# Slot stage of a GNN and mixture-of-experts kernel: gates per expert in each row, four places for rows, a split down product and an earlier register load

## The chip, the cores and the metric

One Trainium2 chip, one of its cores. The time is device microseconds of one execution of the whole program. The kernel is written in Bass: each engine (TensorE, VectorE, ScalarE, GpSimd, SyncE) has its own instruction list, and all order between engines is by semaphores that the code waits on.

## The reference

Input x has 2048 rows of 256, adj is a 2048 x 2048 0/1 matrix. Two layers, each added to its input after a layer norm:

```
x = x + relu( [n @ W_self + b_self, (mask @ n / deg) @ W_nb + b_nb] @ W_comb + b_comb )     n = layernorm(x), mask = adj > 0
h = layernorm(x)
top_v, top_i = top_k(softmax(h @ gate_w + gate_b), 2);   top_w = softmax(top_v)
x = x + sum over the 8 experts e of  top_w of e (0 if not chosen) * ( relu(h @ w1[e] + b1[e]) @ w2[e] + b2[e] )
```

w1 is 8 x 256 x 1024, w2 is 8 x 1024 x 256, all float32.

## The kernel before, in words

The first 250 us compute the first layer in 16 blocks of 128 rows, the routing in four groups of four blocks, and split every expert weight into a high and a low half-precision part (W1H, W1L, and W2S with both). In the routing, VectorE writes each row's data for later into `hrow`: 256 words of the row (high and low halves) and, behind them, `meta`, four words with two gate numbers, the first expert and the token number. GpSimd scatters each row twice, once for each chosen expert, to `hslots` in DRAM, ordered by expert.

Then comes the **slot stage**, which the change is about. It has R = 39 tiles of 128 slots, each tile of one expert, which is found at run time in `tile_expert` and read into a register of each engine. For tile t:

- SyncE copies the expert's W1H (512 KB) from one place of SBUF to another, `w1h_now[u]` with u = t % 2 (the profile calls it XH<-W1H), and loads the tile's 128 rows from `hslots` into `xg` (maskT<-hslots). Its loop body for tile t: register load, wait until the up products of tile t-2 are done (`s_mm1[1]`), copy the weights of tile t; then wait, and load the rows of tile t+2.
- TensorE transposes the rows of tile t+1 (line 1046) in the middle of tile t's step. Its step for tile t has eight pieces, c = 0 to 7: six up products of 128 columns for tile t (lines 1060 to 1062) and the down products for tile t-1 (lines 1071, 1072; 512 and 256 columns). The down products wait for the low half of the hidden rows (line 889) at c = 0 and c = 4. The transposes come after piece 3. Ahead of piece 7 TensorE waits for the weights of tile t+1.
- ScalarE applies relu, scale and bias (line 537), in two halves of a tile, VectorE splits the result into high and low (lines 887, 889), for each half.
- After both halves of tile t, VectorE runs `rows_out(t-1)`: with the expert's number in a register (line 857) it combines the low product and the bias (860), copies the turned rows of tile t+2 (845), adds the high product (866), computes the gate and the destination of the rows of tile t+2 (850, 852, 854), and multiplies by the gate (874), which gives the finished rows in `yg` (the profile's XL) and raises `s_yg`.
- GpSimd copies the destinations to `dst_now` (434) and adds the finished rows to the output in DRAM by an indirect DMA (441), each after the one before has landed.

The loops are written by `slot_steps`: two tiles ahead of a hardware loop, then rounds of four tiles (six on TensorE), then the rest. Where SyncE's wait stands:

```
wait(sp, s_wsel, t + 1)
wait(sp, s_xgT, t + 1)
load_rows(t + 2, u)
```

## Time and profile before

| | |
|---|---|
| median of 3 runs | 522.83 us (520.53 to 524.96) |
| the profiled execution's own time | 521.17 us |
| its span, first to last instruction | 519.2 us |
| mean granted TensorE clock | 0.885 of 2.4 GHz |
| busy: TensorE, VectorE, ScalarE, GpSimd | 72%, 64%, 42%, 29% of the span |

The slot stage begins with the first row load at 258.4 us and ends with the last scatter at 510.1 us. A row of a timeline has the start, the duration, the engine, the line, the operation, and in brackets the idle time ahead of it and what ended that. PE is TensorE, PEld its weight loads, DVE VectorE, SPq the queue of SyncE.

### The profile page before, as it was taken

Reading aid. Unit: us, or ns where it says so; the run is one execution under the profiler, and the core shown is the slowest. Engines: PE = TensorE matmul, PEld = TensorE weight load, DVE = VectorE, ACT = ScalarE, POOL = GpSimd, SP = SyncE. Lnnn points to the kernel's source line nnn. Section 1 sums busy time; section 2 is a strip of 40 time slices with the busy share of each in tenths; the row PEclk is TensorE's granted clock in tenths of the full one; section 3 lists DMA queues with packets and bytes.
Section 4 is the critical chain, followed back from the end, with each engine's and each line's share of the span. In section 5 each row is a group of like instructions: output and inputs, shape, how many; then the busy total and the mean of one; then the engine's idle time right before and its main releaser. Section 6 shows DMA issues by size and latency. Waiting matters only on the chain.

```text
span 519.2 us, 12772 instructions
## 1 busy us (share of the span) xinstructions
PE 373.5 (72%) x3770; PEld 293.1 (56%) x3771; DVE 331.2 (64%) x977; ACT 216.8 (42%) x446; POOL 151.8 (29%) x186
## 2 busy tenths in 40 slices
PE   0459986584736667432069899999999989999980
PEld 0446565574536556331057677777767767767760
DVE  1765468787467747746725667666666667667661
ACT  1234555444344335322125454444544545545440
POOL 3300002213611451162501333223432223323332
PEclk9969998996868678775569999999999999999995
DMA  8922028854775476270443454444444544434410
GB/s 203 326 41 42 1 42 253 219 130 147 204 237 105 143 227 176 102 265 11 167 144 115 124 134 126 113 122 122 129 128 140 135 120 118 125 115 122 155 22 0
DMA packets 41092, 69.40 MB, mean 134 GB/s; under 512 B 5028, under 2 KB 30824, under 8 KB 40936
## 3 DMA queue, kind: packets, MB, share of 16 engines
q1 hardware_dynamic: 31608, 52.19, 29.5%
q0 software_dynamic: 9456, 16.86, 17.6%
q8 instruction: 15, 0.25, 0.2%
q14 instruction: 13, 0.11, 0.1%
HBM read 45.22 MB, written 12.67 MB: 111 GB/s over the span
## 4 chain that ended last, share of the span: by engine, by line
PE 36%; DVE 19%; DMA 15%; issue 10%; POOL 8%; ACT 6%; DVEq 4%; ACTq 1%; SPq 1%; POOLq 0%
DMA w_stage<-in_L_ffn_w_dram 8%; PE bank L1071 7%; POOL hslots L411 6%; PE bank L1060 4%; PE bank L1062 4%; PE bank L1061 4%; PE bank L1072 3%; DMA out_dram<-XL,dst_now 3%; DVE W1L L634 3%; ACT W1H L496 3%; DVEq L857 3%; DMA W2S<-in_x_dram 2%; DVE w_stage L889 2%; DVE w_stage L887 2%; ACT w_stage L537 2%
## 5 line engine op out<-in xcount | busy, mean ns | idle before, releaser
L537 ACT ACTIVATE w_stage<-bank,biasA,scaleA 128x128 f32<-128x128 f32 x312 | 117.5, 457 | 131.7 <-PE bank L1062 131.7
L1060 PE MATMUL bank<-maskT,XH 128*128 128x128 f16 x624 | 122.8, 221 | 8.4 <-issue 4.8
L1071 PE MATMUL bank<-W2S,w_stage 128*128 x312 | 118.3, 380 | 13.1 <-DVE w_stage L889 12.5
L1061 PE MATMUL bank<-maskT,XH 128*128 128x128 f16 x624 | 122.6, 221 | 0.0
L1062 PE MATMUL bank<-maskT,W1L 128*128 128x128 f16 x624 | 122.4, 221 | 0.0
L441 POOL DMA_INDIRECT out_dram<-XL,dst_now x39 | 63.5, 1628 | 171.7 <-DVE XL L874 122.1
L1060 PEld LDWEIGHTS bank<-maskT,XH 128*128 128x128 f16 x624 | 61.8, 99 | 43.1 <-issue 13.0
L1072 PE MATMUL bank<-W2S,w_stage 128*128 x312 | 85.0, 273 | 0.0
L921 PE MATMUL bank<-XH,maskT 128*128 128x257 f16 x256 | 70.7, 309 | 0.7 <-DVE W2S L620 0.7
L922 PE MATMUL bank<-XL,maskT 128*128 128x256 f16 x256 | 70.3, 308 | 0.0
L1061 PEld LDWEIGHTS bank<-maskT,XH 128*128 128x128 f16 x624 | 61.8, 99 | 2.8
L1062 PEld LDWEIGHTS bank<-maskT,W1L 128*128 x624 | 61.8, 99 | 0.4
L887 DVE CAST w_stage<-w_stage 128x512 f16<-128x512 f32 x78 | 34.9, 447 | 36.6 <-ACT w_stage L537 35.4
L889 DVE TENSOR_TENSOR w_stage<-w_stage 128x512 f16<-128x512 f32 x78 | 54.0, 692 | 2.7
L411 POOL DMA_INDIRECT hslots<-hrow,dest_i x32 | 33.2, 1037 | 31.4 <-DVE dest_i L738 22.8
L1071 PEld LDWEIGHTS bank<-W2S,w_stage 128*128 128x128 f16 x312 | 30.4, 98 | 19.1 <-issue 17.4
L998 PE MATMUL bank<-ssq,ones_f 128*128 128x1 f32 x32 | 7.6, 307 | 45.8 <-ACT W1H L496 32.5
L434 POOL COPY dst_now<-tile_dst 128x1 int32 (+1 forms) x39 | 36.7, 940 | 6.1 <-DVE gate L854 6.1
L370 POOL DMA_DIRECT2D adj_rows<-in_adj_dram x16 | 9.5, 596 | 97.2 <-PE bank L909 96.9
L860 DVE SCALAR_TENSOR_TENSOR XL<-bank,scaleY,adj_rows 128x256 f32<-128x256 f32 x39 | 18.9, 483 | 23.9 <-issue 22.1
L998 PEld LDWEIGHTS bank<-ssq,ones_f 128*128 128x128 f32 x32 | 6.2, 243 | 47.5 <-ACT W1H L496 33.4
L921 PEld LDWEIGHTS bank<-XH,maskT 128*128 128x128 f16 x256 | 28.4, 111 | 8.1 <-DVE W2S L620 0.9
(190 smaller groups left out, 647.0 us busy)
## 6 DMA issues: line engine op xcount, KB each, us to landing
XH<-W1H SPq DMA_DIRECT2D x39, 512.0 KB, 3.1
w_stage<-in_L_ffn_w_dram SPq DMA_DIRECT2D x16, 1024.0 KB, 6.1
adj_rows<-in_adj_dram POOLq DMA_DIRECT2D x16, 512.0 KB, 5.6
maskT<-hslots SPq DMA_DIRECT2D x39, 130.0 KB, 2.1
W2S<-in_x_dram SPq DMA_DIRECT2D x4, 512.0 KB, 11.8
x<-in_x_dram SPq DMA_DIRECT2D x16, 128.0 KB, 5.6
out_dram<-x SPq DMA_DIRECT2D x16, 128.0 KB, 4.9
hslots<-zeros SPq DMA_DIRECT2D x9, 130.0 KB, 1.9
```

What stands on the lines that cost most here:

```text
L411: pool.indirect_dma_start(out=hslots, out_offset=AT(ap=dest_i[:, g % 2, c, i:i + 1], axis=0), in_=hrow[:, G * (g % 2) + i], in_offset=None ...
L441: pool.indirect_dma_start(out=out, out_offset=AT(ap=dst_now[:, u:u + 1], axis=0), in_=yg[:, u], in_offset=None, bounds_check=N - 1, oob_is ...
L537: ins = act.activation(act32[:, c], src, ACT.Relu, scale=scaleA[:, bass.ds(e, 1)], bias=biasA[:, bass.ds(e, 1), c:c + 1].rearrange("p a c ...
L887: dve.tensor_copy(hid_h[:, u, part], act32[:, part]).then_inc(s_hidh[half], 1)
L889: dve.tensor_tensor(hid_l[:, u, part], act32[:, part], hid_h[:, u, part], ALU.subtract).then_inc(s_hidl[half], 1)
L921: pe.matmul(agg_ps[u][:, 0:D + 1], maskT[:, u, j], XH[:, j, 0:D + 1], start=(j == 0), stop=False)
L922: ins = pe.matmul(agg_ps[u][:, 0:D], maskT[:, u, j], XL[:, j], start=False, stop=(j == NT - 1))
L1060: pe.matmul(dst, hi, xgT[:, u, kd], start=(kd == 0), stop=False)
L1061: pe.matmul(dst, hi, xgT[:, u, KD + kd], start=False, stop=False)
L1062: ins = pe.matmul(dst, lo, xgT[:, u, kd], start=False, stop=(kd == KD - 1))
L1071: pe.matmul(bank[5 + u][:], hid_h[:, u, c], both, start=(c == 0), stop=False)
L1072: ins = pe.matmul(bank[5 + u][:, 0:D], hid_l[:, u, c], hi, start=False, stop=(c == KI - 1))
```

## The change

- `meta` becomes nine words: a gate for each of the eight experts (zero where not chosen) and the token number as an integer. VectorE builds them in the routing (`gates`, `gate1`). So `gate_values` goes away, and with it its three instructions for each tile (lines 850, 852, 854); `rows_out` reads the gate from the row itself, by the expert's number.
- `xg` gets four places (RING = 4) for two. SyncE's wait ahead of the load of tile t+2 is now for `s_yg` and `s_dst` of tile t-2, from tile 2 on.
- GpSimd waits for the row load itself and adds token number and `beyond` for the destination.
- The down product with 512 columns becomes two of 256, and its low part is summed in the same 256 columns as the rest; so VectorE has one combination (860) instead of two.
- VectorE's register load for `rows_out` stands at the top of the tile's step, ahead of the split of the first half.
- TensorE's loop round has four tiles.

```diff
@@ -33,7 +33,8 @@
...
     R = (2 * N + E * (P - 1)) // P
-    ROW = D + 4
+    ROW = D + E + 1
+    RING = 4
     G = 4
@@ -139,6 +140,8 @@
...
         gate0 = sb("gate0", [P, G], F32)
+        gate1 = sb("gate1", [P, G], F32)
+        gates = sb("gates", [P, 2, G, E], F32)
         chosen = sb("chosen", [P, G, E], BF16)
@@ -175,14 +178,11 @@
...
         t_left = sb("t_left", [P, R], F32)
-        beyond = sb("beyond", [P, R], F32)
+        beyond = sb("beyond", [P, R], I32)
         tile_expert = sb("tile_expert", [P, R], I32)
...
         zeros = sb("zeros", [P, ROW], F32)
-        gate = sb("gate", [P, R], F32)
-        gsel = sb("gsel", [P, 2], F32)
-        tile_dst = sb("tile_dst", [P, R], I32)
         dst_now = sb("dst_now", [P, 2], I32)
@@ -192,8 +192,8 @@
...
         mt_flat = maskT[:].rearrange("p u j s -> p (u j s)")
-        xg = mt_flat[:, 0:4 * ROW].bitcast(F32).rearrange("p (b d) -> p b d", b=2)
-        xgT = mt_flat[:, 2080:3104].rearrange("p (b j s) -> p b j s", b=2, j=4)
+        xg = mt_flat[:, 0:2 * RING * ROW].bitcast(F32).rearrange("p (b d) -> p b d", b=RING)
+        xgT = mt_flat[:, 3072:4096].rearrange("p (b j s) -> p b j s", b=2, j=4)
         yg = XL_flat[:, 0:1024].bitcast(F32).rearrange("p (b d) -> p b d", b=2)
@@ -267,19 +267,20 @@
...
 
-        def slot_steps(eng, step, new_round=None, per_round=4, spare=0, end=R):
-            rounds = (R - 2 - spare) // per_round
+        def slot_steps(eng, step, new_round=None, spare=0):
+
+            rounds = (R - 2 - spare) // RING
             step(0, 0, 0)
...
                     new_round()
-                for j in range(per_round):
-                    step(q * per_round + (2 + j), j % 2, q * (per_round // 2) + (1 + j // 2), j == per_round - 1)
+                for j in range(RING):
+                    step(q * RING + (2 + j), (2 + j) % RING, q + (2 + j) // RING, j == RING - 1)
             if new_round:
                 new_round()
-            for t in range(2 + per_round * rounds, end):
-                step(t, t % 2, t // 2)
+            for t in range(2 + RING * rounds, R):
+                step(t, t % RING, t // RING)
 
@@ -342,23 +343,25 @@
...
 
-            def load_rows(t, u):
+            def load_rows(t, v):
                 row = sp.value_load(tile_row[0:1, bass.ds(t, 1)], min_val=0, max_val=E * REGION)
-                sp.dma_start(xg[:, u], hslots[bass.ds(row, P)]).then_inc(s_xg[u], 16)
+                sp.dma_start(xg[:, v], hslots[bass.ds(row, P)]).then_inc(s_xg[v], 16)
 
...
 
-            def step(t, u, k, last_of_round=False):
+            def step(t, v, k, last_of_round=False):
+                u = v % 2
                 e = sp.value_load(tile_expert[0:1, bass.ds(t, 1)], min_val=0, max_val=E - 1)
...
                 sp.dma_start(w1h_now[:, u], W1H[:, bass.ds(e, 1)].rearrange("p a k i -> p (a k) i")).then_inc(s_wnow[u], 16)
-
                 if is_step(t, 0, R - 3):
-                    wait(sp, s_wsel, t + 1)
-                    wait(sp, s_xgT, t + 1)
-                    load_rows(t + 2, u)
+
+                    if not isinstance(t, int) or t >= 2:
+                        wait(sp, s_yg, t - 1)
+                        wait(sp, s_dst, t - 1)
+                    load_rows(t + 2, (v + 2) % RING)
 
@@ -405,7 +408,7 @@
...
                 pool.wait_ge(s_hlo, G * (g + 1))
-                pool.wait_ge(s_meta, 4 * (g + 1))
+                pool.wait_ge(s_meta, 2 * (g + 1))
                 for i in range(G):
@@ -427,11 +430,14 @@
...
 
-            def scatter(t, u):
+            def step(t, v, k, last_of_round=False):
+
+                u = v % 2
                 pool.nop(nofuse=True)
-                wait(pool, s_wsel, t + 1)
+                wait(pool, s_xg[v], 16 * (k + 1))
                 pool.nop(nofuse=True)
-                pool.tensor_copy(dst_now[:, u:u + 1], tile_dst[:, bass.ds(t, 1)]).then_inc(s_dst, 1)
+                token_now = xg[:, v, D + E:D + E + 1].bitcast(I32)
+                pool.tensor_tensor(dst_now[:, u:u + 1], token_now, beyond[:, bass.ds(t, 1)], ALU.add).then_inc(s_dst, 1)
                 wait(pool, s_dst, t + 1)
@@ -444,10 +450,7 @@
...
                 pool.wait_ge(s_x1st[u], 16 * (NT // 2))
-
-            def step(t, u, k, last_of_round=False):
-                scatter(t, u)
-
+            pool.wait_ge(s_table, 2)
             slot_steps(pool, step, spare=1)
@@ -527,7 +530,8 @@
...
 
-            def step(t, u, k, last_of_round=False):
+            def step(t, v, k, last_of_round=False):
+                u = v % 2
                 e = act.value_load(tile_expert[0:1, bass.ds(t, 1)], min_val=0, max_val=E - 1)
@@ -721,10 +725,12 @@
...
                 wait(dve, s_scat[g % 2], 16 * 2 * G * (g // 2))
-                dve.tensor_copy(meta[:, :, 0], gate0[:]).then_inc(s_meta, 1)
-                dve.scalar_tensor_tensor(out=meta[:, :, 1], in0=ediff[:], scalar=-1.0, in1=gate0[:], op0=ALU.add, op1=ALU.mult).then_inc(s_meta, 1)
-                dve.tensor_scalar(meta[:, :, 2], first[:, 0], -1.0, float(E), ALU.mult, ALU.add).then_inc(s_meta, 1)
-                dve.tensor_copy(meta[:, :, 3], token[:, G * g:G * (g + 1)]).then_inc(s_meta, 1)
+                dve.tensor_copy(meta[:, :, E].bitcast(I32), token[:, G * g:G * (g + 1)]).then_inc(s_meta, 1)
+                dve.tensor_tensor(gates[:, 0], pick[:, 0], over_e(gate0[:]), ALU.mult).then_inc(s_gates, 1)
+                chain(dve.tensor_tensor(gate1[:], ediff[:], gate0[:], ALU.mult))
+                dve.tensor_tensor(gates[:, 1], pick[:, 1], over_e(gate1[:]), ALU.mult).then_inc(s_gates, 1)
+                dve.wait_ge(s_gates, 2 * (g + 1))
+                dve.tensor_tensor(meta[:, :, 0:E], gates[:, 0], gates[:, 1], ALU.add).then_inc(s_meta, 1)
 
@@ -844,44 +850,33 @@
...
 
-            def gate_values(t, u):
-
-                meta = xg[:, u, D:ROW]
-                dve.scalar_tensor_tensor(out=gsel[:, u:u + 1], in0=meta[:, 2:3], scalar=e_of[:, bass.ds(t, 1)],
-                                         in1=meta[:, 1:2], op0=ALU.not_equal, op1=ALU.mult).then_inc(s_gsel, 1)
-                dve.tensor_tensor(tile_dst[:, bass.ds(t, 1)], meta[:, 3:4], beyond[:, bass.ds(t, 1)], ALU.max)
-                wait(dve, s_gsel, t + 1)
-                dve.tensor_tensor(gate[:, bass.ds(t, 1)], meta[:, 0:1], gsel[:, u:u + 1], ALU.add).then_inc(s_wsel, 1)
-
-            def rows_out(t, u, next_rows=None):
-                e = dve.value_load(tile_expert[0:1, bass.ds(t, 1)], min_val=0, max_val=E - 1)
+            def rows_out(t, v, e, next_rows=None):
+                u = v % 2
                 wait(dve, s_mm2, t + 1)
                 wait(dve, s_yg, t)
-                dve.scalar_tensor_tensor(out=y32, in0=bank[5 + u][:, D:2 * D], scalar=scaleY[:, bass.ds(e, 1)],
+                dve.scalar_tensor_tensor(out=y32, in0=bank[5 + u][:, 0:D], scalar=scaleY[:, bass.ds(e, 1)],
                                          in1=b2_all[:, bass.ds(e, 1)].rearrange("p a d -> p (a d)"),
-                                         op0=ALU.mult, op1=ALU.add).then_inc(s_ylo, 1)
+                                         op0=ALU.mult, op1=ALU.add).then_inc(s_y32, 1)
                 if next_rows:
                     rows_turned(*next_rows)
-                wait(dve, s_ylo, t + 1)
-                dve.scalar_tensor_tensor(out=y32, in0=bank[5 + u][:, 0:D], scalar=scaleY[:, bass.ds(e, 1)],
-                                         in1=y32, op0=ALU.mult, op1=ALU.add).then_inc(s_y32, 1)
-                if next_rows:
-                    gate_values(*next_rows)
                 wait(dve, s_y32, t + 1)
-                wait(dve, s_wsel, t + 1)
                 if not isinstance(t, int) or t >= 2:
                     wait(dve, s_add, (t - 1) * 16)
-                dve.tensor_scalar(yg[:, u], y32, gate[:, bass.ds(t, 1)], None, ALU.mult).then_inc(s_yg, 1)
+                dve.tensor_scalar(yg[:, u], y32, xg[:, v, bass.ds(e + D, 1)], None, ALU.mult).then_inc(s_yg, 1)
+
+            def expert_of(t):
+                return dve.value_load(tile_expert[0:1, bass.ds(t, 1)], min_val=0, max_val=E - 1)
 
...
                 rows_turned(t, t)
-                gate_values(t, t)
-
-            def step(t, u, k, last_of_round=False):
+
+            def step(t, v, k, last_of_round=False):
+                u = v % 2
                 last = isinstance(t, int) and t == R - 1
+                e_last = expert_of(t - 1) if is_step(t, 1, R) else None
                 for half in range(2):
                     if last and half == 1:
-                        rows_out(t - 1, 1 - u)
+                        rows_out(t - 1, (v - 1) % RING, e_last)
                     part = slice(4 * half, 4 * half + 4)
@@ -889,14 +884,13 @@
...
                     return
-                if not isinstance(t, int) or t >= 1:
-                    rows_out(t - 1, 1 - u, (t + 2, u) if is_step(t, 0, R - 3) else None)
+                if is_step(t, 1, R):
+                    rows_out(t - 1, (v - 1) % RING, e_last, (t + 2, u) if is_step(t, 0, R - 3) else None)
                 else:
                     rows_turned(t + 2, u)
-                    gate_values(t + 2, u)
 
             slot_steps(dve, step, spare=2)
-            rows_out(R - 1, 0)
+            rows_out(R - 1, (R - 1) % RING, expert_of(R - 1))
 
@@ -1039,11 +1033,11 @@
...
 
-            def turn_rows(t, u, k):
-                wait(pe, s_xg[u], 16 * (k + 1))
+            def turn_rows(t, v, k):
+                wait(pe, s_xg[v], 16 * (k + 1))
                 wait(pe, s_xgc, t)
                 for j in range(4):
-                    ins = pe.transpose(bank[0][:, 64 * j:64 * (j + 1)].bitcast(F16), xg[:, u, j * 64:(j + 1) * 64].bitcast(F16), ident_h[:])
+                    ins = pe.transpose(bank[0][:, 64 * j:64 * (j + 1)].bitcast(F16), xg[:, v, j * 64:(j + 1) * 64].bitcast(F16), ident_h[:])
                 ins.then_inc(s_xgT, 1)
@@ -1066,9 +1060,10 @@
...
                     wait(pe, s_hidl[c // 4], t + 1)
-                both = W2S[:, bass.ds(e, 1), c].rearrange("p a d -> p (a d)")
                 hi = W2S[:, bass.ds(e, 1), c, 0:D].rearrange("p a d -> p (a d)")
-                pe.matmul(bank[5 + u][:], hid_h[:, u, c], both, start=(c == 0), stop=False)
+                lo = W2S[:, bass.ds(e, 1), c, D:2 * D].rearrange("p a d -> p (a d)")
+                pe.matmul(bank[5 + u][:, 0:D], hid_h[:, u, c], hi, start=(c == 0), stop=False)
+                pe.matmul(bank[5 + u][:, 0:D], hid_h[:, u, c], lo, start=False, stop=False)
                 ins = pe.matmul(bank[5 + u][:, 0:D], hid_l[:, u, c], hi, start=False, stop=(c == KI - 1))
@@ -1084,24 +1079,25 @@
...
 
-            def step(t, u, k, last_of_round=False):
+            def step(t, v, k, last_of_round=False):
                 nonlocal e_last, e_next
+                u = v % 2
                 e_now = expert_of(t) if e_next is None else e_next
...
                     if c == KI - 1 and is_step(t, 0, R - 2):
-                        wait(pe, s_wnow[1 - u], 16 * (k + u + 1))
+                        wait(pe, s_wnow[1 - u], 16 * (2 * k + (v + 1) // 2 + 1))
                     up(e_now, t, u, c)
...
                     if c == 3 and is_step(t, 0, R - 2):
-                        turn_rows(t + 1, 1 - u, k + u)
+                        turn_rows(t + 1, (v + 1) % RING, k + (v + 1) // RING)
                     if c == 5:
...
 
-            slot_steps(pe, step, new_round, per_round=6, spare=1)
+            slot_steps(pe, step, new_round, spare=1)
             for c in range(KI):
...
 
```

## Rows read from the trace of the kernel before

**Rows 1.** Busy time by window (us, TensorE, weight loads, VectorE, ScalarE, GpSimd; clock, DMA)
```profile
440.00:500.00 60.00, 57.25 (x692) 44.99 (x690) 41.32 (x110) 30.55 (x82) 19.73 (x20) 1.00 0.45 122
```

**Rows 2.** Timeline of TensorE: tile 2, tiles 19 to 21, tile 38
```profile
276.74 0.23 PE L1060 MATMUL bank<-maskT,XH 128*128 128x128 f16 x1 [0.99 <-issue]
...
384.41 0.28 PE L1046 MATMUL bank<-ident_h,maskT 128*128 128x128 f16 x2
...
386.29 0.38 PE L1071 MATMUL bank<-W2S,w_stage 128*128 x1
...
386.95 0.38 PE L1071 MATMUL bank<-W2S,w_stage 128*128 x1
...
387.73 0.23 PE L1060 MATMUL bank<-maskT,XH 128*128 128x128 f16 x1 [0.29 <-issue]
...
390.46 0.39 PE L1046 MATMUL bank<-ident_h,maskT 128*128 128x128 f16 x4
...
393.00 0.38 PE L1071 MATMUL bank<-W2S,w_stage 128*128 x1
...
496.88 0.23 PE L1060 MATMUL bank<-maskT,XH 128*128 128x128 f16 x1
```

**Rows 3.** Waits of TensorE from 300 to 519: us in total, times, longest
```profile
PE bank L1071 <- DVE w_stage L889: 11.2, 16, 1.1
PE bank L1060 <- issue: 3.8, 5, 1.2
```

**Rows 4.** Timeline of SyncE's queue: row loads and weight copies
```profile
386.90 0.34 SPq L347 DMA_DIRECT2D maskT<-hslots  x1
388.02 0.51 SPq L356 DMA_DIRECT2D XH<-W1H  x1
393.38 0.35 SPq L347 DMA_DIRECT2D maskT<-hslots  x1
394.98 0.50 SPq L356 DMA_DIRECT2D XH<-W1H  x1
```

**Rows 5.** Line 356, the weight copy: from issue to landing
```profile
DMA to landing us min/median/max: 2.9/3.1/4.5
```

**Rows 6.** Timeline of VectorE in the same steps
```profile
384.83 0.42 DVE L845 COPY maskT<-bank 128x512 f16<-128x512 f16 x1 [0.66 <-PE bank L1046]
385.17 0.48 DVE L866 SCALAR_TENSOR_TENSOR XL<-bank,scaleY,XL 128x256 f32<-128x256 f32 x1
...
392.38 0.16 DVE L854 TENSOR_TENSOR gate<-maskT,gsel 128x1 f32 x1
392.80 0.35 DVE L874 TENSOR_SCALAR XL<-XL,gate 128x256 f32<-128x256 f32 x1 [0.25 <-DVE gate L854]
```

**Rows 7.** Timeline of TensorE ahead of the slot stage: long idle gaps
```profile
185.51 0.58 PE L998 MATMUL bank<-ssq,ones_f 128*128 128x1 f32 x2 [4.46 <-ACT W2S L496]
...
197.92 0.45 PE L998 MATMUL bank<-ssq,ones_f 128*128 128x1 f32 x2 [3.84 <-ACT W1H L496]
...
213.69 0.61 PE L1018 MATMUL bank<-gw,hT 128*128 128x8 f32 x4 [3.15 <-ACT hT L510]
```

**Rows 8.** Busy time by window behind such gaps; the clock stands third from the end
```profile
190.00:191.00 1.00, 1.00 (x10) 0.94 (x9) 1.00 (x5) 0.00 (x0) 0.00 (x0) 0.50 1.12 225
198.00:199.00 1.00, 1.00 (x10) 1.00 (x11) 0.55 (x5) 0.21 (x1) 0.00 (x0) 0.55 0.56 127
201.00:202.00 1.00, 1.00 (x8) 0.81 (x7) 1.00 (x2) 0.00 (x0) 0.54 (x1) 0.74 1.01 354
213.00:214.00 1.00, 0.31 (x3) 0.31 (x3) 0.93 (x4) 0.94 (x3) 0.42 (x1) 1.00 1.01 414
```

**Rows 9.** The page's group of the down product's weight loads: busy us, mean ns
```profile
L1071 PEld LDWEIGHTS bank<-W2S,w_stage 128*128 128x128 f16 x312 | 30.4, 98 | 19.1 <-issue 17.4
```

**Rows 10.** Timeline of GpSimd: two scatters, the second released by the first's landing
```profile
369.54 1.68 POOL L441 DMA_INDIRECT out_dram<-XL,dst_now  x1 [3.73 <-DVE XL L874]
...
375.20 1.57 POOL L441 DMA_INDIRECT out_dram<-XL,dst_now  x1 [3.31 <-DMA out_dram<-XL,dst_now]
```

More of the change, by code:

```diff
@@ L102, in gnn_moe_kernel @@
         iota_r = sb("iota_r", [P, R], F32)
-        token = sb("token", [P, NT], F32)
+        token = sb("token", [P, NT], I32)
         minus_half = sb("minus_half", [P, NT], F32)
@@ L238, in gnn_moe_kernel @@
         s_sum, s_cnt, s_tab, s_table, s_prm, s_param, s_b2 = (sem(n) for n in ("s_sum", "s_cnt", "s_tab", "s_table", "s_prm", "s_param", "s_b2"))
-        s_xg = [sem(f"s_xg{u}") for u in range(2)]
-        s_zrow, s_zero, s_dst, s_xgT, s_xgc, s_gsel, s_wsel = (sem(n) for n in ("s_zrow", "s_zero", "s_dst", "s_xgT", "s_xgc", "s_gsel", "s_wsel"))
+        s_xg = [sem(f"s_xg{u}") for u in range(RING)]
+        s_zrow, s_zero, s_dst, s_xgT, s_xgc, s_gates = (sem(n) for n in ("s_zrow", "s_zero", "s_dst", "s_xgT", "s_xgc", "s_gates"))
         s_wnow = [sem(f"s_wnow{u}") for u in range(2)]
@@ L245, in gnn_moe_kernel @@
         s_hidl = [sem("s_hidlA"), sem("s_hidlB")]
-        s_mm2, s_ylo, s_y32, s_yg, s_add = (sem(n) for n in ("s_mm2", "s_ylo", "s_y32", "s_yg", "s_add"))
+        s_mm2, s_y32, s_yg, s_add = (sem(n) for n in ("s_mm2", "s_y32", "s_yg", "s_add"))
         x_t = x.rearrange("(t p) d -> t p d", p=P)
```

## The prediction

> **What bounds the kernel now.** I read the page first: 519.2 us of span, and in its slices TensorE stands at eight or nine tenths in slices 22 to 39. So the slot stage, some 240 of 519 us, is TensorE's. A table of windows over a stretch of it says how full it is and at which clock: in the 60 us from 440 to 500 TensorE is busy for 57.25 and the granted clock is 1.00, which is 2.4 GHz [rows 1]. Then the timeline of TensorE, step by step: tile 2's step begins at 276.74, tile 38's at 496.88, so 36 steps take 220.1 us, **6.12 us each** [rows 2]. A step is eight pieces (six products of 128 columns up, two down) of 0.66 us, from 386.29 to 386.95, and four transposes of 0.22 in all [rows 2]: 8 x 0.66 + 0.22 = 5.50 us. The other 0.6 us are two kinds of gap: the wait for the low half of the hidden rows from VectorE, 11.2 us in 16 waits over the stage, and a restart at the top of a loop round, 3.8 us in five [rows 3]. The weights of the next tile (the copy of W1H into the two halves of XH, 512 KB) are not among these waits. That they are not is what this change turns on.
>
> **How the weight copy is timed now.** SyncE's queue is one line of code after another: copy the weights of tile t, wait, load the rows of tile t+2, copy the weights of tile t+1. Its timeline shows, alternating, rows and weights: rows of tile 22 at 386.90, weights of tile 21 at 388.02, rows of 23 at 393.38, weights of 22 at 394.98 [rows 4]. The last issue to the next is 1.12 us, and 1.60 at the top of SyncE's loop round. A weight copy lands 3.1 us after its issue [rows 5], so the weights of tile 21 are there at about 391.1. TensorE waits for them ahead of the last piece of tile 20's step. That piece's down product begins at 393.00 and its up products 0.33 earlier, at 392.67 [rows 2]. The slack is 1.5 us.
>
> What released SyncE at 386.90? The wait for the gate of tile 20, written by VectorE at line 854; for the next tile that instruction ends at 392.38 + 0.16 = 392.54 and the row load follows at 393.38, 0.84 us later (wait, register load, issue) [rows 4, 6].
>
> **Part 1: SyncE waits for something else, one tile later.** After the change the load of the rows of tile t+2 waits for s_yg >= t-1, the finished rows of tile t-2. Take t = 20: it waits for the finished rows of tile 18. In the trace these are written at 392.80 and last 0.35 us [rows 6], where the gate of tile 20 was there 0.84 us ahead of 386.90, at 386.06. The four places make this wait necessary and sufficient for the rows, and nobody is in a hurry for the rows. But behind it in the same queue stands the weight copy of tile 21, which TensorE wants at 392.67. So a copy that was issued at 388.02 now stands behind an event of about 393. The code makes it a fixed chain: VectorE's rows_out(18) turns the rows of tile 21 in its middle, whose transposes TensorE issues after piece 3 of tile 20's step. From the first transpose (T) on:
> - T to the copy on VectorE: 384.41 to 384.83, 0.42 us [rows 2, 6]; it waits for TensorE there, so VectorE is ready;
> - the final multiplication takes the place of line 866, 0.34 us after the copy's start, and lasts 0.35 [rows 6];
> - to the row load 0.84, from it to the weight copy 1.12, plus 0.48 in one of four steps, 0.12 on average [rows 4];
> - landing 3.1 [rows 5], and about 0.1 to start TensorE (an estimate).
> Sum: 0.42 + 0.34 + 0.35 + 0.84 + 1.12 + 0.12 + 3.1 + 0.1 = **6.4 us from T to the last piece**. TensorE has 0.22 + 3 x 0.66 = 2.2 us of work for it. It stands still for **4.2 us in every step**. The period at full clock is 6.4 + 0.66 (last piece) + 4 x 0.66 (pieces 0 to 3 of the next step) = 9.7 us. The first weights held up are those of tile 3 (the row loads of tiles 2 and 3 wait for nothing), the last those of tile 37: 35 steps.
>
> **Part 2: the clock.** Here the cost has two ends. At 2.4 GHz throughout it is as above. But TensorE now idles 4.2 us per step, and in the middle of the trace idle gaps of that size brought the clock to 1.2 GHz: after 3.84 us of idle to 197.92 the granted clock was 0.55 in the window from 198 and rose again only in the one from 201, 0.74; after 4.46 us to 185.51 the clock was still 0.50 in the window from 190. After 3.15 us to 213.69, though, it had not fallen [rows 7, 8]. A slow clock costs where TensorE is on the path, that is the last piece and pieces 0 to 3, 5 x 0.66 = 3.3 us: at 1.2 GHz throughout 3.3 more per step; during pieces 4 to 6 it costs nothing, it only shortens the stall. The nearest row (197.92) has some 3.7 us at low clock after the restart, half of which is lost, 1.8; the 4.46 gap over 5 us, the full 2.7 to 3.3; one gap of the three nothing. I take 2.1 us per step, and keep 0 and 3.3 for the range.
>
> **Part 3: TensorE's product in two sets of 256.** Per piece 256 + 256 + 256 columns for 512 + 256: the same columns, one more matmul and weight load, 312 of each. In the window of rows 1 weight loads were busy for 45.0 us beside 57.25 us of matmuls, in 60 us: they run at the same time. I take 0; bounds: below zero nothing, as no column goes away; above, all 98 ns of a weight load [rows 9] on the path, below as a rival.
> The loop rounds of TensorE go from six tiles to four, nine for six. A top costs 3.8 / 5 = 0.8 us [rows 3], now once in four steps: 0.2 per step. It isn't hidden, since it lies between the last piece and piece 0.
> **Part 4: VectorE.** Per tile it loses three small instructions (0.16 each or a little more) and one of two 0.48-us combinations [rows 6], about 1.0 us. The register load at the top moves from behind the second half's work to ahead of the first's. All this would shorten the 11.2 us of waits of rows 3; under the new stall, VectorE waits at T anyway, so I give it 0. If the stall were not there, it would be the whole gain (rival 2).
> **Part 5: the rest.** GpSimd's destination becomes an addition for a copy, after a wait for the row load: it is queued behind the previous scatter, which ends long before in a 10-us step; 0. Rows of 1060 for 1040 bytes, 2%: 0.1. In the routing, one instruction and a wait more per group, of which only the last group is on the path: two of line 854's size [rows 6], 0.3. At the end one combination less, -0.5. The two tiles behind the last held-up one run without stall, -0.6. Together -0.7.
>
> **The sum.** Period 9.7 + 0.2 + 2.1 = 12.0 us, against 6.12: 35 x 5.9 = +206. The profiled run took 521.2 (span 519.2 and 2.0 around it): 521.2 + 206 - 0.7 = 726.5. The median of the runs lies 1.7 above the profiled run: **728 us**.
>
> **The rivals.**
> 1. **The clock stays up.** For: the gap of 3.15 us; the stall of 4.2 is not much longer, and each step brings 5.5 us of dense work. Against: both gaps nearest 4.2 were followed by a fall. Period 9.9, 35 x 3.8 = +133: **655 us**. The other end, each path piece at 1.2 GHz: 13.2, +248: 770.
> 2. **Not slower: the queue does not hold the weights up.** The mechanism would be that finished rows of tile t-2 come early enough, at the place of the wait in SyncE's queue. It decides at the time from finished rows to landed weights: 392.67 less 3.1, 0.1, 1.12 and 0.84 gives 387.5 as the latest; they are finished at 392.80 + 0.35, and the code puts them behind the transposes at 390.46 [rows 2, 4, 6]. Against it speaks all of part 1; for it only that I could misread a count by one. Then VectorE's gain counts: a step is bounded by TensorE's 5.50 and by the scatters, each of which waits for the one before: 369.54 to 375.20, 5.66 us, where the DMA released it [rows 10]. 36 x 5.66 + 9 x 0.8 = 211 against 220: **513 us**, 1.8% faster.
> 3. **The added weight loads are not hidden.** The trace has them beside matmuls, as in part 3, but not this pair, two loads of the same matrix. On the path lie five pieces: 5 x 0.098 x 35 = 17 more: **745 us**. The Trainium skill, "TensorE: Matmul & The Clock Gate", Measured speedup vs the span model, says that a weight load overlaps matmuls in flight only if it goes to another row group, which a full 128 x 128 load cannot; by that rule it would be these 17 us. The trace disagrees (45.0 beside 57.25), which is why it has a small chance.
>
> **How the numbers follow.** The forecast (stall, and a clock that falls in most steps, 695 to 775): 0.70. Rival 1 (640 to 695): 0.15. Rival 3: 0.03. A stall that is there but smaller than computed (530 to 640): 0.05. Rival 2: 0.05; within 1%: 0.02. One per cent is about what a measurement of this kernel tells from no change. Faster 0.05, same 0.02, slower 0.93. The range from 648 to 775 takes in rival 1 and the slow-clock end and leaves out less than 2 in 10.
>
> **What the changed profile would show.** Part 1: in TensorE's waits a new first row, an up product waiting for the DMA into XH, some 35 times, about 4 us each (less where the clock is low); SyncE's weight copy about 3 us behind each T; SyncE waiting for VectorE's final multiplication. Part 2: granted clock well below 1.00 in the stage; at 1.00 rival 1 is right. Part 3: pieces of 0.66 us at 1.00, tops of 0.8 us every four tiles. Part 4: VectorE's busy time down by about 1 us a tile, and no wait of TensorE for it. Wrong would be: step starts under 9 us apart, or weight copies issued ahead of the finished rows of tile t-2.

## The result: 44% slower, and where the time went

The changed kernel takes 752.0 us at the median of four runs (747.1 to 754.5), the kernel before 522.1. The ratio is 1.438, with an interval of 1.428 to 1.449. Predicted were 728, with 648 to 775 as the range. The profiled execution has a span of 752.4 us, 233.2 more than before.

TensorE's waits from 262 us on show the whole of it. (Line numbers have moved: 1054 to 1056 are the up products, 1065 to 1067 the three down products, 1040 the transposes, 851 the copy of the turned rows, 865 the final multiplication, 348 the row load, 358 the weight copy.)

```profile
PE bank L1054 <- DMA XH<-W1H: 157.7, 36, 5.5
...
PE bank L1054 <- issue: 9.5, 9, 1.1
PE bank L1065 <- DVE w_stage L884: 1.7, 2, 1.1
```

The wait for VectorE, which led in [rows 3] with 11.2 us, is down to 1.7. In its place stands a wait for the weights: 157.7 us in 36 waits, 35 in the steps that the prediction named and one of 3.45 at the start of the stage, which the kernel before has as well. SyncE's own waits say what held the copies up, with 35 times too:

```profile
SPq L347 <- DVE XL L865: 333.9, 35, 12.3
```

One round of the chain, on TensorE (start, duration, in brackets the idle time ahead and its end):

```profile
402.73 0.39 PE L1040 MATMUL bank<-ident_h,maskT 128*128 128x128 f16 x4
...
409.07 0.23 PE L1054 MATMUL bank<-maskT,XH 128*128 128x128 f16 x1 [3.97 <-DMA XH<-W1H]
...
409.63 0.42 PE L1065 MATMUL bank<-W2S,w_stage 128*128 x1
...
410.91 0.42 PE L1065 MATMUL bank<-W2S,w_stage 128*128 x1
...
413.05 0.27 PE L1065 MATMUL bank<-W2S,w_stage 128*128 x1
413.16 0.27 PE L1066 MATMUL bank<-W2S,w_stage 128*128 x1
413.27 0.27 PE L1067 MATMUL bank<-W2S,w_stage 128*128 x1
...
413.72 0.27 PE L1065 MATMUL bank<-W2S,w_stage 128*128 x1
...
414.04 0.39 PE L1040 MATMUL bank<-ident_h,maskT 128*128 128x128 f16 x4
```

on VectorE:

```profile
403.15 0.42 DVE L851 COPY maskT<-bank 128x512 f16<-128x512 f16 x1 [2.40 <-PE bank L1040]
403.50 0.34 DVE L865 TENSOR_SCALAR XL<-XL,maskT 128x256 f32<-128x256 f32 x1
```

and on SyncE's queue:

```profile
404.69 0.35 SPq L348 DMA_DIRECT2D maskT<-hslots  x1
405.85 0.50 SPq L358 DMA_DIRECT2D XH<-W1H  x1
416.12 0.35 SPq L348 DMA_DIRECT2D maskT<-hslots  x1
417.25 0.51 SPq L358 DMA_DIRECT2D XH<-W1H  x1
```

Read it downward in time: first transpose 402.73, copy 403.15, final multiplication 403.50 to 403.84, row load 404.69, weight copy 405.85, TensorE again at 409.07, next transposes at 414.04. The weight copy is issued 2.0 us behind the finished rows; in [rows 4, 6] the copy of 388.02 was issued 5 us ahead of them (392.80 + 0.35). The landing of the 39 weight copies has a median of 3.3 us, 3.1 in [rows 5]; here it counts in full, and so do the slow ones: after 13 of the 35 held-up copies TensorE starts 4.0 to 4.3 us behind the issue.

```profile
DMA to landing us min/median/max: 2.9/3.3/4.3
```

The clock, in windows of the same step (columns as in [rows 1]):

```profile
411.00:412.00 1.00, 1.00 (x10) 0.80 (x8) 0.45 (x2) 0.48 (x2) 0.00 (x0) 0.50 0.00 0
412.00:413.00 1.00, 1.00 (x13) 0.87 (x11) 1.00 (x2) 0.00 (x0) 0.00 (x0) 0.71 0.00 0
413.00:414.00 1.00, 1.00 (x16) 0.94 (x14) 0.07 (x1) 0.00 (x0) 0.00 (x0) 1.00 0.00 0
```

(The clock stands third from the end.) Behind 3.97 us of idle it is at 0.50, which is 1.2 GHz; pieces last 1.28 us (409.63 to 410.91) until it rises in the window from 412, then 0.67 (413.05 to 413.72). Over the 60 us that answer to [rows 1]:

```profile
440.00:500.00 60.00, 35.88 (x356) 30.97 (x354) 15.08 (x32) 13.56 (x36) 10.55 (x10) 0.78 0.24 65
```

From the transposes of tile 3 (287.27) to those of tile 38 (728.48) 35 periods take 441.2 us, 12.61 each; the same 35 took 214.6 before (279.43 to 493.99), 6.13 each. That is 226.6 of the 233.2. The stage began 7.7 us later in this execution (first row load at 266.1 for 258.4). That is no part of the change: in the five runs e1_swap, e3_warm, e6_latewait, e9_sp8 and e10_all8, whose code ahead of the stage is the same, it begins between 257.7 and 261.1. The last tiles give back 1 us.

The four terms of the period, as means over the 35 and with the prediction's in brackets: first transpose to row load 1.99 (0.42 + 0.34 + 0.35 + 0.84 = 1.95); row load to weight copy 1.23 (1.24); weight copy to TensorE 3.58 (3.2); TensorE to the next transposes 5.81 (3.3 + 0.2 + 2.1 = 5.6).

### The profile page after: what moved, and what is told of

Read it like the earlier page. It is cut to its first block, busy times and chain, and to the rows that moved or that the text cites. A ratio compares the mean times of both kernels' runs of the same rounds, so it can differ in the third digit from the quotient of the medians.

```text
span 752.4 us, 13507 instructions
## 1 busy us (share of the span) xinstructions
PE 451.4 (60%) x4082; PEld 377.6 (50%) x4083; DVE 299.5 (40%) x825; ACT 216.9 (29%) x446; POOL 157.1 (21%) x186
## 4 chain that ended last, share of the span: by engine, by line
PE 38%; DMA 26%; DVE 10%; issue 8%; SPq 7%; POOL 4%; ACT 3%; DVEq 2%; ACTq 0%; POOLq 0%
DMA XH<-W1H 17%; DMA w_stage<-in_L_ffn_w_dram 6%; PE bank L1054 6%; PE bank L1055 5%; PE bank L1056 5%; PE bank L1065 4%; PE bank L1066 4%; PE bank L1067 4%; POOL hslots L414 4%; SPq L347 2%; SPq L356 2%; SPq L348 2%; DVE W1L L638 2%; ACT W1H L499 2%; DMA W2S<-in_x_dram 2%
## 5 line engine op out<-in xcount | busy, mean ns | idle before, releaser
L1054 PE MATMUL bank<-maskT,XH 128*128 128x128 f16 x624 | 154.4, 261 | 167.3 <-DMA XH<-W1H 157.7
L1054 PEld LDWEIGHTS bank<-maskT,XH 128*128 128x128 f16 x624 | 74.8, 120 | 189.6 <-DMA XH<-W1H 164.0
L447 POOL DMA_INDIRECT out_dram<-XL,dst_now x39 | 74.6, 1913 | 393.2 <-DVE XL L865 382.5
L1055 PE MATMUL bank<-maskT,XH 128*128 128x128 f16 x624 | 154.7, 262 | 0.0
L1056 PE MATMUL bank<-maskT,W1L 128*128 128x128 f16 x624 | 153.7, 261 | 0.0
L882 DVE CAST w_stage<-w_stage 128x512 f16<-128x512 f32 x78 | 33.3, 427 | 252.3 <-ACT w_stage L541 251.5
L1065 PE MATMUL bank<-W2S,w_stage 128*128 x312 | 102.8, 330 | 1.8 <-DVE w_stage L884 1.7
L1066 PE MATMUL bank<-W2S,w_stage 128*128 x312 | 102.1, 327 | 0.0
L1067 PE MATMUL bank<-W2S,w_stage 128*128 x312 | 101.7, 326 | 0.0
L1055 PEld LDWEIGHTS bank<-maskT,XH 128*128 128x128 f16 x624 | 75.1, 120 | 7.8
L1056 PEld LDWEIGHTS bank<-maskT,W1L 128*128 x624 | 75.6, 121 | 0.1
L851 DVE COPY maskT<-bank 128x512 f16<-128x512 f16 x39 | 16.6, 425 | 90.3 <-PE bank L1040 90.3
L1067 PEld LDWEIGHTS bank<-W2S,w_stage 128*128 128x128 f16 x312 | 36.7, 118 | 9.5
L1065 PEld LDWEIGHTS bank<-W2S,w_stage 128*128 128x128 f16 x312 | 37.3, 119 | 2.6 <-issue 2.5
L1066 PEld LDWEIGHTS bank<-W2S,w_stage 128*128 128x128 f16 x312 | 37.0, 119 | 0.5
```

The source lines that it names most:

```text
L447: pool.indirect_dma_start(out=out, out_offset=AT(ap=dst_now[:, u:u + 1], axis=0), in_=yg[:, u], in_offset=None, bounds_check=N - 1, oob_is ...
L1054: pe.matmul(dst, hi, xgT[:, u, kd], start=(kd == 0), stop=False)
L1055: pe.matmul(dst, hi, xgT[:, u, KD + kd], start=False, stop=False)
L1056: ins = pe.matmul(dst, lo, xgT[:, u, kd], start=False, stop=(kd == KD - 1))
L1065: pe.matmul(bank[5 + u][:, 0:D], hid_h[:, u, c], hi, start=(c == 0), stop=False)
L1066: pe.matmul(bank[5 + u][:, 0:D], hid_h[:, u, c], lo, start=False, stop=False)
```

## The experiments

Each is given with its median and its ratio to the kernel before, timed on the same chip.

**e1_swap: the weights ahead of the wait.** SyncE's loop in the changed kernel, with two lines in another order:

```diff
-                weights of tile t:   value_load, wait(s_mm1[1], t - 1), dma_start(w1h_now[:, u], ...)
+                weights of tile t+1: value_load, wait(s_mm1[1], t), dma_start(w1h_now[:, 1 - u], ...)
                 if t >= 2: wait(s_yg, t - 1); wait(s_dst, t - 1)
                 load_rows(t + 2, (v + 2) % RING)
```

(with the weights of tile 0 ahead of the loop)

> The changed kernel, but in SyncE's loop the weight copy of tile t+1 stands ahead of the wait for the finished rows and the row load of tile t+2. Theory A (the weight copy is held up behind that wait in SyncE's queue): the copy is issued again at the start of each step, TensorE's wait for it goes away, the period falls from 12.8 us to between 5.7 and 6.1, the whole to 505 to 525 us, clock 1.00 in the stage. Rival B (the stall comes from another part of the change, such as the split product, GpSimd's wait for the rows or contention of the transfers): it stays above 650 us.

Measured: **511.9 us, ratio 0.979 (0.970 to 0.987)**. The stall is gone; so it is the place in the queue and nothing else of the change. TensorE's timeline has a step of 5.52 to 5.64 us between transposes and one longer step per loop round, 6.73 us, but for one of 9.48 near the start of the stage (from 296.91), in which the mean granted clock was 0.82:

```profile
421.09 0.23 PE L1060 MATMUL bank<-maskT,XH 128*128 128x128 f16 x1 [0.92 <-issue]
...
423.85 0.39 PE L1046 MATMUL bank<-ident_h,maskT 128*128 128x128 f16 x4
...
429.38 0.39 PE L1046 MATMUL bank<-ident_h,maskT 128*128 128x128 f16 x4
...
435.01 0.39 PE L1046 MATMUL bank<-ident_h,maskT 128*128 128x128 f16 x4
```

Its 60 us have TensorE busy at full clock, VectorE less than in [rows 1] in spite of more tiles:

```profile
440.00:500.00 60.00, 56.45 (x749) 51.38 (x747) 34.33 (x72) 30.14 (x80) 21.31 (x21) 1.00 0.42 111
```

**e2_before_yg: the wait alone, in the kernel before.**

```diff
                     wait(sp, s_xgT, t + 1)
+                    if not isinstance(t, int) or t >= 2:
+                        wait(sp, s_yg, t - 1)
                     load_rows(t + 2, u)
```

> The kernel before, with one line more: SyncE waits also for the finished rows of tile t-2 ahead of the row load of tile t+2. Nothing else of the change. Theory A: this line alone makes the loss. The chain from transposes to weights is longer than in the changed kernel by the second combination and the gates on VectorE, about 1 us, so a period of 12.5 to 14 us and 735 to 795 us in all. Rival B: the wait alone costs little, under 620 us.

Measured: **794.1 us, ratio 1.518 (1.507 to 1.530)**. One line costs 271 us, more than the whole change; the wait for `s_dst`, which the change adds beside it, isn't needed for the loss. Its period is 13.91 us; the chain to the row load is 3.06 us for 1.99, since the second combination and the gates lie on it. One step (TensorE, then SyncE):

```profile
420.85 0.39 PE L1048 MATMUL bank<-ident_h,maskT 128*128 128x128 f16 x4
...
429.07 0.29 PE L1062 MATMUL bank<-maskT,XH 128*128 128x128 f16 x1 [5.85 <-DMA XH<-W1H]
```

```profile
424.04 0.34 SPq L347 DMA_DIRECT2D maskT<-hslots  x1
425.16 0.51 SPq L356 DMA_DIRECT2D XH<-W1H  x1
```

So the other parts of the change help even under the stall, by about 42 us (794 to 752). Of the 1.31 us between the two periods, 1.07 are the shorter chain that the stall hangs on and 0.22 the time from the weight copy to TensorE (3.80 for 3.58).

**e3_warm: the clock.** The changed kernel, TensorE kept at work in the stall by 16 matmuls a tile; the results in bank 7 are used by nobody:

```diff
+                    if c == KI - 1 and is_step(t, 2, R - 3):
+                        for _ in range(16):
+                            pe.matmul(bank[7][:], ident_h[:], W2S[:, 0, 0], start=True, stop=True)
                     if c == KI - 1 and is_step(t, 0, R - 2):
                         wait(pe, s_wnow[1 - u], ...)
```

> The changed kernel with 16 matmuls of 512 columns into an unused bank ahead of TensorE's wait for the weights, in tiles 2 to 36; they compute nothing that is used. At 2.4 GHz they take 3.4 us, less than the stall. Theory A with the clock as second term (low clock costs 2.4 us per step on the path): granted clock near 1.00, period 10.2 to 10.6 us, 660 to 685 us. Rival C (the longer path from weights to transposes has nothing to do with the clock): the time stays at 745 to 755, or gets worse by the added work.

Measured: **687.8 us, ratio 1.317 (1.307 to 1.326)**, 64 us less than the changed kernel though it has 576 matmuls more (16 in each of 36 tiles, 2 to 37). The chain ahead of the restart stays (1.99 + 1.24 + 3.64 us); what falls is the time from weights to transposes, from 5.81 to 4.12 us on average. This is the clock's part, shown. The median is 3 us outside the expected interval, and the reason is in the loop: a step without a round top, such as that of 9.66 us from 422.43, has 3.34 us from weights to transposes (428.75 to 432.09), where 3.3 had been added up for 2.4 GHz:

```profile
422.43 0.39 PE L1040 MATMUL bank<-ident_h,maskT 128*128 128x128 f16 x4
...
428.75 0.23 PE L1054 MATMUL bank<-maskT,XH 128*128 128x128 f16 x1 [0.42 <-DMA XH<-W1H]
...
432.09 0.39 PE L1040 MATMUL bank<-ident_h,maskT 128*128 128x128 f16 x4
```

but at six of the eight tops on the path the clock falls after all. At the one shown, the rest of the stall (1.9 us) and the top (1.7) come close together, and the 3.3 us become 6.8 (404.8 to 411.6). The windows around one top and away from one:

```profile
403.00:409.00 6.00, 2.52 (x22) 2.02 (x23) 1.51 (x3) 1.50 (x4) 0.00 (x0) 0.87 0.18 55
409.00:414.00 5.00, 5.00 (x57) 4.55 (x56) 1.14 (x4) 1.51 (x4) 0.30 (x1) 0.82 0.00 0
...
420.00:427.00 7.00, 7.00 (x78) 5.41 (x75) 3.32 (x7) 2.74 (x8) 2.27 (x2) 1.00 0.12 38
427.00:434.00 7.00, 6.58 (x80) 5.27 (x77) 2.57 (x6) 3.01 (x8) 0.00 (x0) 1.00 0.25 70
```

**e6_latewait: one piece off the path.** The changed kernel; TensorE waits for the weights where it uses them:

```diff
-                    if c == KI - 1 and is_step(t, 0, R - 2):
-                        wait(pe, s_wnow[1 - u], 16 * (2 * k + (v + 1) // 2 + 1))
+                    if c == 0 and is_step(t, 1, R):
+                        wait(pe, s_wnow[u], 16 * (2 * k + v // 2 + 1))
```

> The changed kernel with TensorE's wait for the weights of tile t+1 moved from ahead of the last piece of tile t to the top of tile t+1's step. The chain from transposes to landed weights stays, but one piece (0.66 us at 2.4 GHz, 1.32 at 1.2) leaves the path and goes under the stall. Theory A: 35 x 0.66 to 1.32 = 23 to 46 us less, 706 to 729 us. Rival (the period is set by something else than this chain, for example by the scatter or by VectorE's halves): no change, 745 to 755.

Measured: **706.0 us, ratio 1.347 (1.338 to 1.356)**, 46 us less. The period falls to 11.41, by 1.20: the path from weights to transposes goes from 5.81 to 4.50, by 1.31, while the chain ahead of it stays (2.02 + 1.23 + 3.66). Two things left the path. TensorE's loop tops, which lie between the last piece and the first, are now under the stall too: no gap of theirs is left in the held-up steps, and that is 0.24 us per step (8 x 1.06 over 35). The other 1.07 us are the piece, which lasts 0.66 us at 2.4 GHz and 1.28 at 1.2. One step of it:

```profile
433.32 0.39 PE L1040 MATMUL bank<-ident_h,maskT 128*128 128x128 f16 x4
...
439.70 0.28 PE L1054 MATMUL bank<-maskT,XH 128*128 128x128 f16 x1 [3.35 <-DMA XH<-W1H]
...
443.62 0.39 PE L1040 MATMUL bank<-ident_h,maskT 128*128 128x128 f16 x4
```

**e9_sp8 and e10_all8: the slow landings.** The changed kernel with loop rounds of eight tiles, on SyncE alone or everywhere (`per = RING * laps`, laps = 2).

> The changed kernel with rounds of eight tiles instead of four in SyncE's loop alone. In the changed kernel two of four weight copies take 4.1 to 4.3 us from issue to TensorE's restart (the one behind SyncE's round top and the next), the other two 3.2 to 3.3. Theory F (what is slow is a copy near SyncE's own round top): now two of eight are slow, and the time falls by about 8 x 0.9 = 7 us for the landings and 4 x 0.5 = 2 us for the tops, to 740 to 746. Rival G (it goes by the place in xg or by the other engines' loops): still two of four are slow, 748 to 752.

> The changed kernel with rounds of eight tiles on every engine. If the slow landings go by the loops of the other engines, only two of eight are slow here, and with half of TensorE's tops (1.1 us each) gone the time is 735 to 742. If they go by the place in xg, two of four stay slow and the time is 742 to 750. It also shows what a top of TensorE's loop costs under the stall: the steps without one should be 2.0 us shorter between weights and transposes than those with one, as in the changed kernel (6.7 against 5.6 on average), or less if the clock takes its place.

Measured: **737.8** and **728.5 us** (two runs each; ratios 1.418 and 1.400). Both medians are below the intervals that I gave; of the two runs of e9_sp8 one, 741.6 us, lies inside. In the changed kernel 13 of 35 copies took 4.0 to 4.3 us from issue to restart, in most loop rounds two of four. In e9_sp8 it was 8 of 35, and six of these came in the step behind a top of TensorE, whose tops still stood every four tiles; so it isn't SyncE's own top alone (theory F falls). In e10_all8 it was 6 of 35: three in the first loop round, the others at two of the four later tops of TensorE. So it isn't the place in `xg` either (that rival falls).

The traces show what a slow copy meets: the scatter of the finished rows. The same rows that release SyncE release it, and GpSimd's instruction begins 1.0 to 1.6 us ahead of the weight copy in all but the last steps:

```profile
391.56 1.66 POOL L447 DMA_INDIRECT out_dram<-XL,dst_now  x1 [11.70 <-DVE XL L865]
```

Here are the queues in the 2.45 us behind the issue of three copies of the changed kernel. q1 carries SyncE's transfers, q0 the scatters; the numbers are packets, MB and the share of the 16 DMA engines. The copy of 405.85 landed after 3.18 us:

```profile
q1 hardware_dynamic: 234, 0.60, 69.4%
```

that of 392.58 after 4.08 us:

```profile
q1 hardware_dynamic: 190, 0.38, 43.9%
q0 software_dynamic: 72, 0.07, 25.8%
```

and that of 583.78 after 3.15 us. It was issued behind SyncE's round top, as were the copies of five other rounds that took 3.96 to 4.26, but its scatter moved 3 KB instead of 131:

```profile
q1 hardware_dynamic: 127, 0.47, 47.7%
q0 software_dynamic: 140, 0.00, 3.8%
```

The 35 copies divide by this. Where the scatter's packets began 1.05 to 1.21 us behind the copy's issue and moved 50 to 131 KB, the copy took 3.96 to 4.26 us (13 of them); where they began 2.1 or 2.2 us behind it, 3.50 and 3.65 (2); where they began 2.5 us behind it or later, 2.9 to 3.3 (18); and where they began early but moved only 3 or 18 KB, 3.15 and 3.52 (2). In e3_warm, e6_latewait, e9_sp8 and e10_all8 each copy above 3.8 us for the tiles 3 to 37 has a scatter of at least 50 KB that began within 1.25 us, and each with a scatter from 2.4 us on took 3.3 us or less. So a slow copy here is one that has the DMA engines together with the scatter. Why the scatter's packets begin at 1.1 us in some steps and at 2.5 in others, and what the tops have to do with it, isn't shown.

A step with a top took 6.93 us from weights to transposes in the changed kernel, without one 5.48: 1.06 is the gap itself, the rest is the clock by the reading of e3_warm.

**e7_swap_olddown, e4_swap_oldload, e8_before_topload: the parts without the stall.** In e7 the 512-column product and both combinations are back in e1_swap; in e4 the register load is back in `rows_out`; e8 is the kernel before with only the load moved:

```diff
 e7  -  pe.matmul(bank[5 + u][:, 0:D], hid_h[:, u, c], hi, ...);  pe.matmul(bank[5 + u][:, 0:D], hid_h[:, u, c], lo, ...)
     +  pe.matmul(bank[5 + u][:], hid_h[:, u, c], both, ...)          and a second scalar_tensor_tensor in rows_out
 e4  -  e_last = expert_of(t - 1)          at the top of step
     +  e = dve.value_load(tile_expert[0:1, bass.ds(t, 1)], ...)      at the top of rows_out
 e8  the reverse of e4, in the kernel before
```

> e1_swap with the down product as in the kernel before: one matmul of 512 columns and one of 256 per piece, and two combinations on VectorE. If the split is free on TensorE and e1_swap is bounded by TensorE, this is within 3 us of e1_swap. Rival D (the 312 added weight loads cost something on TensorE): this one is faster than e1_swap by more than 3 us. Rival E (the dropped combination is what took VectorE off the path): slower by more than 3 us.

> e1_swap with VectorE's register load back in rows_out, behind the second half. If the load at the top is worth what I gave it once the stall is gone, this is slower than e1_swap by 3 to 9 us (0.1 to 0.25 us of VectorE's 0.96 us load per tile reaches TensorE). Rival: the load at the top delays the first half by as much as it saves, and the two are within 2 us.

> The kernel before with VectorE's register load alone moved to the top of the tile's step. e4_swap_oldload was 12.7 us slower than e1_swap, so the load at the top is worth 5 to 12 us here too if it acts by itself: 511 to 518 us. Rival: in the kernel before VectorE comes late to the first half, so the load at the top only moves the delay: 520 to 526 us.

Measured: e7 **519.5 us** (0.994, 0.990 to 0.997), e4 **524.6** (1.004, 1.001 to 1.007), e8 **523.7** (1.006, 1.002 to 1.010), beside 511.9 for e1_swap.

e7 puts back two things at once, so its time alone doesn't part them; the traces do. The split costs TensorE nothing that can be seen: its shortest steps are 5.52 us with it (e1_swap) and 5.50 without (the kernel before). What the change gains here is the dropped combination (rival E). With it back, TensorE waits for VectorE's halves again (262 to 500 us; in e1_swap it was 1.5 us in 2 waits):

```profile
PE bank L1074 <- DVE w_stage L893: 8.8, 25, 0.8
```

e4 was slower than e1_swap by 12.7 us, more than the 3 to 9 expected. TensorE has hardly a wait for VectorE in it. But `rows_out` ends up to 1.1 us later (transposes to row load 3.0 for 1.95 in some tiles), the weights behind it in SyncE's queue come 1.1 us later too, and at TensorE's tops the steps are 7.1 to 9.5 us long instead of 6.73 (and 10.0 for the 9.48). In those of 9.33, 9.47 and 10.0 us the mean granted clock was 0.82 to 0.83. Four waits for the weights are back, and the top's gap is longer (1.66 for 0.92; why isn't shown):

```profile
PE bank L1061 <- issue: 14.3, 10, 1.7
...
PE bank L1061 <- DMA XH<-W1H: 1.2, 4, 0.6
```

e8: the load at the top is worth nothing by itself. VectorE comes late to the first half in the kernel before, and the load then stands ahead of that half. From 262 to 500 us TensorE's wait for VectorE is 16.8 us in 28 waits, in the kernel before 11.2 in 15 (e8, then before):

```profile
PE bank L1074 <- DVE w_stage L892: 16.8, 28, 1.0
PE bank L1071 <- DVE w_stage L889: 11.2, 15, 1.4
```

The reading is that VectorE has the room to hide the load only after the 1.0 us per tile has gone from it. The parts don't add up one by one.

**e5_swap_pe8: a version that beats both.** e1_swap with rounds of eight tiles on TensorE.

> e1_swap with rounds of eight tiles instead of four in TensorE's loop. In e1_swap a step with a round top lasts 6.73 us and the others 5.61, so a top costs 1.1 us, and four or five of nine tops go away: 505 to 509 us, if nothing else binds. Rival: the scatters, each behind the one before (5.66 us apart at the least in the kernel before), bind instead, and the time stays within 2 us of e1_swap.

Measured: **508.0 us, ratio 0.973 (0.968 to 0.978)**. Seven of eight steps are 5.5 to 5.65 us, the eighth 6.73. Its interval overlaps that of e1_swap; the steps show the gain, as the 35 periods take 201.8 us for 207.7. The next bound may be close, which no run tests: between 330 and 470 us GpSimd's scatters waited for the one before in 22 of 25 cases.

```profile
POOL out_dram L453 <- DMA out_dram<-XL,dst_now: 80.3, 22, 4.1
```

## Why the prediction was right, and where it was off

**Part 1, the queue: right, and shown.** The place was named (weight copy behind the wait for the finished rows), the number of stalls was 35 as counted, the chain from transposes to weight copy took 3.21 us where 3.19 had been added up from [rows 2, 4, 6]. e1_swap takes the mechanism out and the loss goes with it; e2_before_yg puts it alone into the kernel before and the loss comes. The mis-sized term is the landing: 3.1 + 0.1 taken, 3.58 measured, 0.4 x 35 = 13 us. [rows 5] already had a maximum of 4.5, and I took the median. In the kernel before a slow landing cost nothing, as it fell into the slack. The step missed is that the finished rows release the scatter as well as the row load and the weight copy behind it, so that copy and scatter move together and the copy lands later in 13 of 35 steps.

**Part 2, the clock: right in kind, the middle value a little low.** TensorE to the next transposes took 5.81 for 5.6; with 3.34 for the pieces at full clock (e3_warm) and 0.25 for the tops, the clock took 2.2 us per step, 77 us in all, for the 2.1 that I took between 0 and 3.3. e3_warm shows 64 us of it directly. That 2.1 came so near has luck in it, as it was picked between single gaps whose losses ran from nothing to 3.3. Rival 1 (655 us) falls. This term's 0.2 us and the landing's 0.4, times 35, are the 21 us between 206 and 226.6.

**Part 3: the split right, the top too small.** The split shows no cost, and rival 3 falls: a down product of 256 columns begins 0.11 us after the one before, at 413.05, 413.16 and 413.27 in the changed kernel, and the piece lasts 0.67 us for 0.66. The prediction took a rule on weight loads from the Trainium skill, "TensorE: Matmul & The Clock Gate"; it stands there under The mechanism, which says that a weight load overlaps matmuls in flight only when its row group differs. The trace disagrees: in the 60 us of e1_swap above, loads of the full array were busy for 51.38 us beside 56.45 us of matmuls. The top's cost was taken as 0.8; it is 1.04 to 1.09 in the changed kernel's steps.

**Part 4: given 0 under the stall, and that was wrong.** I let VectorE's saving count for nothing because VectorE waits at T. But the saving after T counts: one combination and the gates lie between the turned rows and the finished ones. My chain had used their absence (0.34 for 0.34 + 0.48 and more), so the sum was right, and the sentence about part 4 wasn't: e2_before_yg, which has both, needs 1.07 us more from transposes to row load in each period. Without the stall, rival 2's price of 513 us for the rest of the change was close to e1_swap's 511.9, in part by luck: it was made of scatters 5.66 us apart and tops of 0.8, while e1_swap has TensorE's steps of 5.52 to 5.64 and tops of 1.1.

## What to carry to other kernels

When a wait is moved or exchanged on a queue, list what else is issued from that queue behind it, and take the time at which the latest of these is wanted, not the time of the transfer that the wait protects. A ring with more places makes a later release possible for its own loads; it does nothing for the copy that stands behind them in program order, and putting the urgent copy first costs nothing. List also what else the same event releases: here it was the scatter, and a landing beside it took up to 4.3 us for the 3.1 that had been read. And a stall of some 4 us per step on TensorE is to be priced with the clock: of the 230 us lost here, 64 went away with the idle time filled.

## What the runs showed of the hardware

- Idle gaps of 3.5 to 5.5 us, once per step, brought TensorE to 1.2 GHz for a part of each of the 35 steps (0.78 on average from 440 to 500); 16 idle-filling matmuls of 512 columns kept it at 1.00 except around six loop tops.
- The same 512 KB copy inside SBUF landed 2.9 to 3.3 us behind its issue where the scatter's packets began 2.5 us behind it or later, and 3.96 to 4.26 where they began at 1.05 to 1.21 us and moved 50 KB or more.
- A register load on VectorE that nobody waits for by name was worth 12.7 us in one kernel (e4 against e1_swap) and nothing in the other (e8). In the first it moved a weight copy on SyncE's queue by up to 1.1 us, through two engines.
